# Cross-attention on one core: where the values' bias is added, how the bias columns are made, when mask and keys' weights arrive, and the width of the last score block

### What does this kernel compute?

```python
a = _layer_norm(audio_kv, ln_gamma, ln_beta)
Q = (hidden_states @ Wq.T).reshape(B, Tt, HEADS, HEAD_DIM).transpose(0, 2, 1, 3)
K = (a @ Wk.T).reshape(B, Ta, HEADS, HEAD_DIM).transpose(0, 2, 1, 3)
V = (a @ Wv.T).reshape(B, Ta, HEADS, HEAD_DIM).transpose(0, 2, 1, 3)
scores = jnp.einsum('bhtd,bhsd->bhts', Q, K) * scale
scores = jnp.where(mask, scores, jnp.float32(-jnp.inf))
attn = jax.nn.softmax(scores, axis=-1)
out = jnp.einsum('bhts,bhsd->bhtd', attn, V)
out = out.transpose(0, 2, 1, 3).reshape(B, Tt, D) @ Wo.T
return hidden_states + jnp.tanh(gate) * out
```

### What was edited?

- The values' bias is added while the attention is split into high and low parts (`split_attn_hi`, `split_attn_lo`, `last_split_hi`, `last_split_lo`), one instruction for each head group in place of one for two groups. The pass of the bias through Wo (`out_bias_sums`, `out_bias_columns`, a ScalarE copy, a VectorE scaling) is gone, and `finish_out` and `finish_last` add only x.
- The bias columns of keys and values: in place of 16 one-column matmuls (`biases`), four small DMAs copy rows of `x_all` into 32 rows, one TensorE transpose turns them, and one VectorE reduction adds the parts.
- The mask's copies come behind all four low splits of x's first block on VectorE, and the matmul that counts keys behind k == 3 in place of k == 2. The load of the keys' weights waits until x's first block has landed.
- The third block of scores uses 105 columns of kT in place of 128, and the memset of kT's padding is gone.

```diff
@@ sync engine
             load_xT(1)
+            sp.wait_ge(xT_first[DC - 1], 16)
             sp.dma_start(wk_raw, weights(wkT)).then_inc(wk_in, 16)
...
             load_ctx(2)
+            sp.wait_ge(part_kept, 2)
+            for k in range(DC):
+                sp.dma_start(bias_rows[2 * G * k:2 * G * (k + 1)],
+                             x_all[HEAD_DIM * k:HEAD_DIM * k + 1].rearrange("o (a p) -> o a p", p=P)
+                             ).then_inc(bias_rows_in, 16)
             sp.dma_start(wo_raw, weights(woT)).then_inc(wo_in, 16)
@@ tensor engine
-            def biases():
-                for i in range(2):
-                    for g in range(G):
-                        last = nc.tensor.matmul(bias_bank[:, i * G + g:i * G + g + 1],
-                                                w_part[:, i, g * P:(g + 1) * P], pick_beta[:],
-                                                start=True, stop=True)
-                last.then_inc(bias_in_psum, 1)
...
-                    if i == 0 and k == 2:
+                    if i == 0 and k == 3:
                         pe.wait_ge(maskT_kept, 1)
...
-                        last = nc.tensor.matmul(ps_s[:, j, c * T:(c + 1) * T],
-                                                kT[at, b % 2, g, c * P:(c + 1) * P],
+                        last = nc.tensor.matmul(ps_s[0:rows[c], j, c * T:(c + 1) * T],
+                                                kT[at, b % 2, g, c * P:c * P + rows[c]],
                                                 q_sb[at, g, b * T:(b + 1) * T], start=True, stop=True)
...
-            def out_bias_sums():
-                pe.wait_ge(vb_ready, 1)
-                pe.wait_ge(wo_in, 16)
-                pe.wait_ge(k_kept, 2 * G - 1)
-                column_sums(out_bank, vb_cols, wo_raw).then_inc(ob_part_in_psum, 1)
-
-            def out_bias_columns():
-                pe.wait_ge(ob_part_kept, 1)
-                for m in range(DC):
-                    last = nc.tensor.matmul(out_bank[:, m:m + 1], w_part[:, 0, out_columns(m)], pick_beta[:],
-                                            start=True, stop=True)
-                last.then_inc(ob_in_psum, 1)
...
                     pe.wait_ge(q_kept, G * QN)
+                    pe.wait_ge(bias_rows_in, 16 * DC)
+                    nc.tensor.transpose(bias_bank, bias_rows[:], ident[0:2 * G * DC, 0:2 * G * DC]).then_inc(bias_in_psum, 1)
                     std_transpose(0, ps_av)
@@ scalar engine
-                nc.scalar.copy(attnTh[:, 2 * half:2 * half + 2, 0:cols], attnT[:, 2 * half:2 * half + 2, 0:cols]
-                               ).then_inc(attn_hi, 1)
+                nc.scalar.activation(attnTh[:, g, 0:cols], attnT[:, g, 0:cols], ACT.Identity,
+                                     bias=v_bias[:, g:g + 1]).then_inc(attn_hi, 1)
...
-                nc.scalar.copy(attnTh[:, g, EARLY:QCOLS], attnT[:, g, EARLY:QCOLS]).then_inc(last_hi, 1)
+                nc.scalar.activation(attnTh[:, g, EARLY:QCOLS], attnT[:, g, EARLY:QCOLS], ACT.Identity,
+                                     bias=v_bias[:, g:g + 1]).then_inc(last_hi, 1)
...
-                if b == 0:
-                    act.wait_ge(ob_part_in_psum, 1)
-                    nc.scalar.copy(w_part[:, 0], out_bank).then_inc(ob_part_kept, 1)
@@ vector engine
             split_xT_lo(0, 0)
             split_xT_lo(0, 1)
+            split_xT_lo(0, 2)
+            split_xT_lo(0, 3)
             dve.wait_ge(mask_in, 32)
             nc.vector.tensor_copy(maskT[:, 0:SC - 1], mask_u8[:, 0:SC - 1])
             nc.vector.tensor_copy(maskT[0:S_LAST, SC - 1], mask_u8[0:S_LAST, SC - 1]).then_inc(maskT_kept, 1)
-            split_xT_lo(0, 2)
-            split_xT_lo(0, 3)
...
             nc.vector.tensor_scalar(mask_bias, by_batch, 1.0, -MASKED, ALU.subtract, ALU.mult)
+            split_xT_lo(1, 0)
             dve.wait_ge(count_in_psum, 1)
...
-                nc.vector.tensor_tensor(attnTl[:, at, 0:cols], attnT[:, at, 0:cols], attnTh[:, at, 0:cols],
-                                        ALU.subtract).then_inc(attn_lo, 1)
+                nc.vector.scalar_tensor_tensor(attnTl[:, g, 0:cols], attnT[:, g, 0:cols], v_bias[:, g:g + 1],
+                                               attnTh[:, g, 0:cols], ALU.add, ALU.subtract).then_inc(attn_lo, 1)
...
-                nc.vector.scalar_tensor_tensor(x_rows[:, u % 2], piece_bank(u)[:, 0:QCOLS],
-                                               out_bias[:, u % DC:u % DC + 1], x_rows[:, u % 2],
-                                               ALU.add, ALU.add).then_inc(out_ready, 1)
+                nc.vector.tensor_tensor(x_rows[:, u % 2], piece_bank(u)[:, 0:QCOLS], x_rows[:, u % 2],
+                                        ALU.add).then_inc(out_ready, 1)
...
-            nc.vector.memset(kT[:, :, :, S:SC * P], 0.0).then_inc(pads_ready, 1)
...
-            dve.wait_ge(bias_in_psum, 1)
-            nc.vector.tensor_copy(kv_bias[:].rearrange("p i g -> p (i g)"), bias_bank[:, 0:2 * G]
-                                  ).then_inc(bias_ready, 1)
...
             keep_nT_lo(1, 1)
+            dve.wait_ge(bias_in_psum, 1)
+            nc.vector.tensor_reduce(kv_bias[:].rearrange("p i g -> p (i g)"),
+                                    bias_bank.rearrange("p (k a) -> p a k", k=DC), mybir.AxisListType.X,
+                                    ALU.add).then_inc(bias_ready, 1)
...
-                if b == 0:
-                    dve.wait_ge(ob_in_psum, 1)
-                    nc.vector.tensor_scalar(out_bias[:], out_bank[:, 0:DC], gate_sb[:, 1:2], None, ALU.mult
-                                            ).then_inc(ob_ready, 1)
```

More of the change, by code:

```diff
@@ L96, in xattn_program @@
         ident = sb("ident", [P, P])
-        std_rows = sb("std_rows", [QB * SC, P])
-        pick_beta = sb("pick_beta", [P, 1])
+        std_rows = sb("std_rows", [2 * G * DC, P])
         kv_bias = sb("kv_bias", [P, 2, G])
-        out_bias = sb("out_bias", [P, DC])
         gate_sb = sb("gate_sb", [P, 2])
@@ L135, in xattn_program @@
         bg_cols = maxima_flat[:, 2 * D + P:2 * D + 2 * P].rearrange("p (k n) -> p k n", k=DC)
-        vb_cols = recip_bc[:, 0:P].rearrange("p (k n) -> p k n", k=G)
         maskT = recip_bc[:, P:P + SC * B].rearrange("p (c b) -> p c b", c=SC)
@@ L150, in xattn_program @@
         mean_bank = [ps_s[:, 1], ps_s[:, 3]]
-        bias_bank = ps_s[:, 0]
+        bias_rows = std_rows
+        bias_bank = ps_av[:, P:P + 2 * G * DC]
         out_bank = ps_w[:, 0]
@@ L195, in xattn_program @@
         q_in_psum, q_kept = sem("q_in_psum"), sem("q_kept")
-        bias_in_psum, bias_ready, pads_ready = sem("bias_in_psum"), sem("bias_ready"), sem("pads_ready")
-        vb_ready, ob_part_in_psum, ob_part_kept = sem("vb_ready"), sem("ob_part_in_psum"), sem("ob_part_kept")
-        ob_in_psum, ob_ready = sem("ob_in_psum"), sem("ob_ready")
+        bias_ready = sem("bias_ready")
+        bias_rows_in, bias_in_psum = sem("bias_rows_in"), sem("bias_in_psum")
         waited_dve, waited_pool = sem("waited_dve"), sem("waited_pool")
@@ L337, in _ @@
                     load_cT(b + 3, 0)
-                if b == QB - 1:
-                    sp.wait_ge(ob_ready, 1)
                 if b >= QB - 1 and b - QB + 1 < PIECES:
@@ L444, in _ @@
                         weight_mean(1)
-                    elif i == QN - 1 and k == 2:
-                        biases()
             def k_projection(b, g):
@@ L452, in k_projection @@
                         pe.wait_ge(w_lo, DC)
-                        pe.wait_ge(bias_ready, 1)
                     elif g == G - 1:
@@ L458, in k_projection @@
                     pe.wait_ge(k_kept, G * b - 1)
-                    if b == 2:
-                        pe.wait_ge(ob_ready, 1)
-                    elif b >= QB + 2:
+                    if b >= QB + 2:
                         pe.wait_ge(out_ready, b - QB - 1)
@@ L498, in scores @@
             def scores(b, g):
-                if b == 0 and g == 0:
-                    pe.wait_ge(pads_ready, 1)
-                else:
+                if b >= 1 or g >= 1:
                     pe.wait_ge(s_kept, SC * (G * b + g))
@@ L589, in out_projection @@
             def out_projection(u):
-                pe.wait_ge(attn_lo, 2 * (u // DC) + 2)
+                pe.wait_ge(attn_lo, G * (u // DC + 1))
                 pe.wait_ge(k_kept, G * (u + QB + 1) + G - 1 if u < PIECES - 1 else G * B)
@@ L601, in most_out @@
                 if m == 0:
-                    pe.wait_ge(attn_lo, 2 * QN)
+                    pe.wait_ge(attn_lo, G * QN)
                     pe.wait_ge(s_kept, SC * G * B)
@@ L663, in _ @@
                 v_projection(n, 2)
-                if b == 0:
-                    out_bias_sums()
                 if b >= QB:
@@ L673, in _ @@
                     values(b, g)
-                if b == 0:
-                    out_bias_columns()
             b = LAST - 1
@@ L813, in keep_attn, with split_attn_hi @@
```

(55 more changed lines are left out.)

### Where does the old version spend its time?

One profiled execution on the slowest core, in us unless ns is written; L12 is line 12 of the kernel. 1 busy time (PEld: TensorE's weight loads), 2 busy tenths in 40 slices (PEclk: granted clock), 3 DMA queues, 4 the chain that ended last, 5 costly groups with the idle time before them and its releaser, 6 DMA issues.

```text
span 474.9 us, 13078 instructions
## 1 busy us (share of the span) xinstructions
PE 464.8 (98%) x5518; PEld 400.0 (84%) x5518; DVE 392.2 (83%) x653; ACT 331.1 (70%) x566; POOL 100.8 (21%) x71
## 2 busy tenths in 40 slices
PE   8999999999999899999999999999999999999997
PEld 7989978787878688888888888888888888888886
DVE  6386899788889879798988788997989888889972
ACT  4462757888787777878687787678775775847740
POOL 0000012221312222221312221222213122225700
PEclk9999999999999999999999999999999999999999
DMA  8994331221313050323232330504031223101001
GB/s 264 327 288 160 123 128 33 92 89 54 113 47 119 17 182 1 126 74 121 64 121 95 90 111 3 181 18 135 1 85 46 76 69 124 50 20 40 27 13 69
DMA packets 31842, 45.10 MB, mean 95 GB/s; under 512 B 5736, under 2 KB 23960, under 8 KB 31784
## 3 DMA queue, kind: packets, MB, share of 16 engines
q1 hardware_dynamic: 31784, 44.27, 29.7%
HBM read 40.24 MB, written 4.02 MB: 93 GB/s over the span
## 4 chain that ended last, share of the span: by engine, by line
PE 69%; DVE 16%; ACT 4%; POOL 4%; issue 4%; DMA 1%; SPq 1%; DVEq 0%; POOLq 0%
PE ps_w L371 17%; PE ps_w L372 15%; PE ps_w L373 15%; PE ps_s L511 8%; PE ps_av L531 5%; DVE probs L1140 4%; POOL maxima L949 4%; DVE maxima L1135 2%; DVE maxima L1131 2%; PE ps_av L544 2%; ACT ctx_sb L801 2%; PE ps_s L371 2%; PE ps_s L372 1%; PE ps_s L373 1%; DVE prob_sums L1148 1%
## 5 line engine op out<-in xcount | busy, mean ns | idle before, releaser
L949 POOL PARTITION_ALL_REDUCE maxima<-maxima x64 | 99.7, 1558 | 333.0 <-DVE maxima L1135 333.0
L772 ACT ACTIVATE probs<-ps_s,key_all 128x400 f32<-128x400 f32 x180 | 110.0, 681 | 26.1 <-PE ps_s L511 23.9
L779 ACT ACTIVATE probs<-probs 128x1200 f32<-128x1200 f32 x60 | 72.5, 1208 | 55.4 <-DVE probs L1140 54.9
L1140 DVE TENSOR_TENSOR probs<-probs,maxima 128x1200 f32<-128x1200 f32 x60 | 84.4, 1406 | 18.8 <-POOL maxima L949 18.8
L511 PEld LDWEIGHTS ps_s<-q_sb,kT 32*128 32x128 f32 x1536 | 48.6, 186 | 17.4 <-issue 16.7
L511 PE MATMUL ps_s<-q_sb,kT 32*128 32x100 f32 x1536 | 59.3, 283 | 0.0
L1131 DVE TENSOR_TENSOR maxima<-probs 128x400 f32<-128x400 f32 x60 | 34.7, 578 | 17.8 <-ACT probs L772 17.8
L371 PE MATMUL ps_w<-wqh,wkh 128*128 128x362 f32 x128 | 43.9, 343 | 0.0
L372 PE MATMUL ps_w<-wql,wkh 128*128 128x362 f32 x128 | 42.3, 330 | 0.0
L1151 DVE TENSOR_TENSOR prob_sums<-prob_sums,probs 128x400 f32<-128x400 f32 x56 | 40.2, 718 | 1.9
L373 PE MATMUL ps_w<-wqh,wkl 128*128 128x362 f32 x128 | 41.3, 322 | 0.0
(11 more groups left out here) (185 smaller groups left out, 967.5 us busy)
## 6 DMA issues: line engine op xcount, KB each, us to landing
cT<-in_ctxT SPq DMA_DIRECT2D x32, 361.0 KB, 3.5
ctx_sb<-in_ctx SPq DMA_DIRECT2D x16, 512.0 KB, 3.8
ctx_sb<-in_ctx SPq DMA_DIRECT2D x16, 210.0 KB, 4.5
std_bc<-std_scratch SPq DMA_DIRECT2D x16, 180.5 KB, 3.3
recip_bc<-recip_scratch SPq DMA_DIRECT2D x56, 50.0 KB, 1.9
v_all<-in_xT SPq DMA_DIRECT2D x3, 800.0 KB, 7.4
x_all<-in_xT SPq DMA_DIRECT2D x12, 200.0 KB, 3.1
out_columns_dram<-x_all SPq DMA_DIRECT2D x12, 200.0 KB, 4.3
```

What stands on the lines that cost most here:

```text
L772: nc.scalar.activation(probs_of(b)[:, g, c].rearrange("p (j t) -> p j t", j=HG), ps_s[:, :, c * T:(c + 1) * T], ACT.Identity, bias=key_all ...
L779: nc.scalar.activation(probs_of(b)[:, g], probs_of(b)[:, g], ACT.Exp, scale=scale).then_inc(probs_ready, 1)
L949: nc.gpsimd.partition_all_reduce(rowmax[:, g % 2], colmax[:, g % 2], P, bass.bass_isa.ReduceOp.max).then_inc(rowmax_ready, 1)
L1140: nc.vector.tensor_tensor(probs_of(b)[:, g], probs_of(b)[:, g], rowmax[:, g % 2:g % 2 + 1].to_broadcast([P, SC, GT]), ALU.subtract).then_i ...
```

### How long did it take before?

| | |
|---|---|
| time, median of three | 476.53 us (476.51 to 476.83) |
| profiled execution: its own time | 476.72 us |
| profiled execution: span | 474.9 us |
| PE (TensorE matmul) busy | 464.8 us, 98% |
| DVE (VectorE) busy | 392.2 us, 83% |
| ACT (ScalarE) busy | 331.1 us, 70% |
| POOL (GpSimd) busy | 100.8 us, 21% |
| granted TensorE clock | 1.0 |

### What did the forecast say?

The prediction took TensorE, 98% busy, to bound the kernel, unless the softmax chain ends later. Its terms, -0.9 -1.4 -1.3 -1.5 +0.5, summed to -4.6 us, so 471.9 us, with an 80% range of 469.8 to 474.6.

### Did it help?

Faster: a run takes 0.54% less time than it did.

The changed kernel takes 474.35 us (median of 22 runs, 473.4 to 477.51) beside 476.87 us for the kernel before in the same comparisons. The ratio is 0.9946 with a 95% interval of 0.9936 to 0.9956, so it is faster by about 2.6 us. The profiled execution took 474.25 us with a span of 472.5 us, 2.4 us less than before.

A forecast was written before the change was run, and what follows sets the result against it.

The forecast's parts named there:

- the gap closed: Prologue: VectorE's 1.92 us wait for the mask goes when the mask comes behind the four low halves of x: -0.9 us.
- the sixteen one-column matmuls: Prologue, key and value biases: they hold PE from 43.56 to about 45.25; one 0.25 us transpose replaces them: -1.4 us.
- x's second block lands earlier: Prologue: holding back the keys' weights lets this block land earlier, so no new gap was expected; no size given.
- The scores at 105 columns: All 64 score sets: 0.03 to 0.04 us less each, 2.0 us at most, counted as 1.5 us.
- The matmuls behind Values in batch 0: One-column matmuls from 88.41 to 89.73: their own time and 0.33 us of waiting vanish, -1.3 us.
- The column sums ahead of Values: Batch 0, sums over Wo: they vanish, but Values' last head group awaits the exponential ending at 87.64; counted as nothing.
- The splits: Attention split in three batches: four instructions instead of two on ScalarE and on VectorE, where the chain is tight: +0.5 us.
- the tail: End of the kernel: nothing changes visibly there; no time counted.
- its strongest way to slower: Softmax chain sets the batches' pace once PE is shortened; longer splits and prologue lateness add waits: 478 us; slower 0.03.

### Why the direction was right and the gain smaller than forecast

The prediction was 471.9 us, 4.6 us less than before; measured are 474.35 us, 2.6 us less by the ratio. That is inside its range of 469.8 to 474.6 us, but only 0.25 us from the upper end. Its parts stood up unequally: two held, one term was worth nothing, and one cost was too small.

**The main cause of the measured gain: the prologue got shorter by about 2.4 us, and the softmax chain starts with it.** With only the mask's copies moved, the keys' weights held back and the bias columns made by DMA and one transpose, the kernel took 475.04 us beside 477.12, ratio 0.9950 (0.9937 to 0.9964): 2.4 us. The prediction had 0.9 us for the gap closed and 1.4 us for the sixteen one-column matmuls, 2.3 together. This step was right in mechanism, and near in size. The matmuls gave a little more, 1.6 to 1.65 us in each of the five traces with the new prologue. Just ahead of their place TensorE was 0.3 to 1.2 us earlier than in the kernel before's trace, 0.5 us in the changed kernel's and 0.8 in the mean; two further traces with the old prologue scatter there from 0.5 us later to 0.2 us earlier. So the 0.9 us for the gap fits the mean, and no single trace could have shown it. That x's second block lands earlier when the keys' weights are held back is not shown: ScalarE starts on it at 12.1 to 13.7 us in the five traces with the weights held back, and at 12.1 to 13.7 us in the three without.

**The scores at 105 columns: right in mechanism, a little too much.** Forecast were 1.5 us; with this alone the kernel took 475.81 us, 1.3 us less (0.9 to 1.8 by the interval). A set of 24 went from 0.93 to 0.89 us, as forecast from 8 matmuls at 19/4 ns each. Over 64 sets that makes 2.4 us and not the "2.0 us at most" of the prediction, so a larger part than it thought does not come through. Nothing is won in batches 0 to 3, where the chain sets the pace; some 0.03 us a set is won from batch 5 on.

**The matmuls behind Values in batch 0: this step failed.** The prediction gave 1.3 us for taking the one-column matmuls over Wo's bias, and their 0.33 us of waiting, off TensorE. It is true that batch 1 starts 1.4 us earlier. But with the whole bias pass left out and nothing else, the kernel took 477.87 us beside 477.12 (ratio 1.0019, 1.0010 to 1.0028): nothing is gained. The clock does not hide a gain there, as the spans compared at the same mean clock (475.75 beside 475.4 us at 0.996, 475.2 beside 475.15 at 1.0) show none either. What the runs show in its place is that in batches 0 to 3 the softmax chain bounds the kernel, and that TensorE waits for it wherever it comes early. The changed kernel's trace has the places. The column sums ahead of Values, 0.9 us, went at once into a new wait of 0.95 us for batch 0's last exponential; this the prediction had seen, and it rightly counted them as nothing. Of the 1.4 us won behind Values, 0.25 us go in batch 1's sums, which took 1.18 us in place of 0.89, and 0.6 us at the last head group of batch 1's Values, with a new wait of 0.45 us for the exponential. The other 0.6 us last through batches 2 and 3, whose waits are old and hardly grow (0.44 to 0.52 us, 2.07 to 2.18 us). With the clock kept up by filler, 0.5 of them are gone behind batch 4, where TensorE waits for VectorE's keys: 0.48 us in the kernel before, and 0.99 us here. How much of that last part is the chain's own pace and how much the finer splits of batch 4 was not separated. The prediction used this argument for the column sums and did not follow it into the next batches for the matmuls behind Values. The profile before had the signs: the waits for the exponential in batches 2 and 3, and in batch 1 an exponential that ended about 0.1 us (an estimate) before TensorE needed it.

**The splits: foreseen, too small.** The prediction counted 0.5 us for four instructions in place of two, and nothing for the tail. With the old splits put back and the values' bias left out, the kernel had a ratio of 0.9919 (0.9905 to 0.9932) against 0.9946, so the finer splits cost 1.3 us; at a full clock alone it is 0.7 us, from only two runs of the one kernel. The traces show 0.5 us of it in batch 4, behind a fall of the clock in both kernels, 0.34 us in batch 8, 0.17 in batch 12 and 0.24 in the tail. On ScalarE the split takes 2.19 us instead of 1.62 and on VectorE 2.27 instead of 1.90, and in the tail each of ScalarE's four last splits takes 378 ns instead of 275. The tail was the part left out: it is a chain of VectorE and ScalarE, and some of these instructions lie in it.

**The sum.** 2.4 (prologue) and 1.3 (scores) less 0.7 to 1.3 (splits), with nothing for the bias pass, makes 2.4 to 3.0 us; measured are 2.6. Of the 2.0 us that the forecast had too much, 1.3 are the bias pass, 0.2 to 0.8 the splits and 0.2 the scores, with 0.1 us of the prologue the other way. The prediction named the failed step itself as its strongest way to slower, the softmax chain setting the pace of the batches, but priced it as a loss of the whole gain (478 us) and not as one term that comes to nothing.

**The clock.** In the changed kernel's profiled execution the granted clock falls behind the 2.18 us in which TensorE waits in batch 3: it is 0.57 in the stretch from 160 to 164 us, part of it at 1.2 GHz instead of 2.4. In the kernel before's it stayed at 1.00 behind 2.07 us. The fall is no mark of the change: the mean clock of the span was below 0.998 in 9 of 22 runs after, and in 15 of 32 runs of the kernel before. Time goes with it, 0.6 us in the changed kernel (a median of 474.49 us in seven runs at 0.996, 473.92 in twelve at 1.0), and 3.1 to 3.6 us in two runs at 0.992 and 0.993. But it is not what took the forecast's 2 us: with both kernels at 1.0 the gain is 2.7 to 3.0 us (473.92 us against medians of 476.94 and 476.63), still far from 4.6. With nine matmuls whose results are unused put in the wait the clock stayed at full level, and the kernel took 474.13 us, ratio 0.9935 (0.9915 to 0.9955), no difference that the intervals bear; in its trace most of what the clock gave back went into the wait for VectorE's keys in batch 4. The Trainium skill, TensorE: Matmul & The Clock Gate, section What's actually happening, describes the clock as throttled by default and released by activity; the trace agrees as far as it goes, with the clock at 0.57 behind the wait of 2.18 us and at 1.00 when the wait was filled.

### What carries over to other kernels?

A saving on the busiest engine counts only up to the next place where that engine waits for a slower chain, or would wait if it came earlier. Such a place need not show a wait in the old trace (batch 1 here had none), so compare, batch by batch, when the chain's result is ready with when the busy engine asks for it, before adding the saving to the sum. Here an earlier start of the chain itself, by a shorter prologue, came through in full. When a bias is folded into an existing instruction, price the new form and the extra instructions on the engines that carry it, above all in the tail, where little runs beside them. And compare kernels by the starts of a repeated piece of work: the lead, batch by batch, shows where it is won and where it is given back.

### What was not expected of the hardware?

The same 128 by 100 split takes 275 ns on ScalarE as a plain copy and 378 ns as Identity with a bias column; on VectorE it is 252 ns as a subtraction of two tensors and 312 ns with the bias column added in the same instruction. The tile attn_split of the kernel after, durations ns min/median/max:

```profile
L794 ACT ACTIVATE attn_split<-attn_all,kv_bias x16: 532/626/630, 178.4 to 454.2; 128x400 fp32r<-128x400 f32 x12, 128x300 fp32r<-128x300 f32 x4
...
L799 ACT ACTIVATE attn_split<-attn_all,kv_bias x4: 377/378/380, 457.8 to 461.3; 128x100 fp32r<-128x100 f32 x4
L1184 DVE SCALAR_TENSOR_TENSOR attn_split<-attn_all,kv_bias,attn_split x4: 311/312/322, 458.8 to 461.7; 128x100 fp32r<-128x100 f32 x4
```

And of the kernel before:

```profile
L820 ACT CAST attn_split<-attn_all x8: 690/869/880, 180.7 to 456.1; 128x800 fp32r<-128x800 f32 x6, 128x600 fp32r<-128x600 f32 x2
...
L825 ACT CAST attn_split<-attn_all x4: 274/275/278, 460.4 to 463.7; 128x100 fp32r<-128x100 f32 x4
L1217 DVE TENSOR_TENSOR attn_split<-attn_all,attn_split x4: 252/252/264, 461.3 to 464.0; 128x100 fp32r<-128x100 f32 x4
```

If the 0.1 us that the form with the bias adds at 100 columns is also added at 400 (an estimate), it makes 0.4 of the 0.57 us that the batch's split grew on ScalarE, and the rest is for halving the size. The Trainium skill, VectorE: DVE Perf Modes, in its section on the TRN2 errata, says that VectorE and ScalarE pay a fixed extra per instruction whose source is in SBUF, so that many small ones pay it many times; the trace agrees, as an 800-column split took 869 ns and a 100-column one 275 ns, far more than an eighth.

A wait of nearly the same length, 2.07 us in one execution and 2.18 us in another, was followed by a full clock in the one and by a half clock in the other; of the seven traced executions in which this wait was not filled, six had the fall behind it. In the kernel with the prologue's part and the 105-column scores, runs whose mean clock was 0.996 took 473.17 to 474.05 us and those at 0.993 took 474.93 and 474.97; in the kernel before those at 0.993 took 478.14 to 478.97 us and those at 1.0 took 476.49 to 476.99. By the medians of all the kernels run here, an execution at 0.996 takes up to 0.6 us more than one at 1.0, and one at 0.992 or 0.993 takes 1.0 to 3.4 us more. How long the fall lasts varies too: in the execution of the kernel with the prologue's part and the 105-column scores at 0.993 the clock was still at 0.53 in the stretch from 164 to 168 us. And a long wait is not needed for it. With the prologue's part alone the clock was at 0.62 from 88 to 92 us, though TensorE had not waited longer than 0.33 us at any place since the first microseconds, and a set of scores then came 1.5 us later; what brought this fall is open.
